# Summing the scan's outputs on TensorE: six of 24 adds per chunk leave GpSimd, and two scaling passes change slot

## The edit

The first three products of a chunk are written into the accumulators themselves (`ya` is now three tiles of 512 columns: two for A units and one for B units), so they need no add. Units 3 to 20 are added as before, each to accumulator u mod 3. The last three products are not added on POOL: PE sums, with identity matmuls in float32 into the PSUM banks of `y_a` and `y_b` (`G`), the skip term (`xc` times a diagonal matrix of `D_param`), the three accumulators, and the last three products. `mixer_out` multiplies that sum by `zs`, which stays in SBUF. `y_init`, `zs_copy` and `y1_copy` go; `xc_copy` goes to other PSUM banks (`cv`, that is `F[0:2]`), and `turn1` waits until `ut` has read it; `split_r` moves to PSUM. `scale_x` moves from slots 0 and 1 to 9 and 10 of the same body.

```diff
-A_RING, H_RING, Y_RING, B_RING, G_RING = 3, 3, 2, 2, 2
+A_RING, H_RING, Y_RING, B_RING, G_RING = 3, 3, 3, 2, 2
+N_ADD = NU - 6
...
-ACT_AT = dict(copy1=0, x_evac=2, conv_tanh=3, scale_x=(0, 1), ...
+Y_AT = dict(skip=21, sums=22, last_pair=23)
+ACT_AT = dict(copy1=0, x_evac=2, conv_tanh=3, scale_x=(9, 10), ...
...
-        ya = [sb(f"ya{i}", [P, 2 * CH]) for i in range(2)]
-        yb = sb("yb", [P, HALF])
+        ya = sb("ya", [P, 3, CH])
...
             def turn1(c):
-                turn(c, 0, [])
+                turn(c, 0, [(s_ut_ready, c)])
...
             def in_z(c):
-                wait(pe, s_ut_ready, c)
+                wait(pe, s_yg_ready, 2 * (c - 1))
...
+            y_a, y_b = G[0], G[1][:, 0:HALF]
+            def add_up(sums, stop=False):
+                for j, (dst, src) in enumerate(sums):
+                    last = mm(dst, ident[:], src, start=False, stop=stop and j == len(sums) - 1, skip_group_check=True)
+                return last
+            def y_skip(c, par, post):
+                if post:
+                    pe.wait_ge(s_eg_ready, c * EX)
...
+                mm(y_a, d_diag[:, 0, :], xc[par][:, A], start=True, stop=False, skip_group_check=True)
+                mm(y_b, d_diag[:, 1, :], xc[par][:, B], start=True, stop=False, skip_group_check=True)
+            def y_sums(c):
+                pe.wait_ge(s_y_added, (c + 1) * N_ADD)
+                add_up([(y_a, ya[:, 0, :]), (y_a, ya[:, 1, :]), (y_b, ya[:, 2, 0:HALF]), (y_b, ya[:, 2, HALF:])])
+            def y_last_pair(c):
+                pe.wait_ge(s_hc_ready, (c + 1) * NU - 1)
+                add_up([(y_a, hc[0]), (y_a, hc[1])], stop=True)
+            def y_last(c):
+                pe.wait_ge(s_hc_ready, (c + 1) * NU)
+                add_up([(y_b, hc[2][:, 0:HALF]), (y_b, hc[2][:, HALF:])], stop=True).then_inc(s_y_done, 1)
...
             def misc(slot, i, par, post, pre):
                 if pre and slot == PE_AT["turn1"]:
                     turn1(i + 1)
+                if post and slot == 0:
+                    y_last(i - 1)
...
                         misc(slot, i, par, post, pre)
+                    if u == Y_AT["skip"]:
+                        y_skip(i, par, post)
+                    if u == Y_AT["sums"]:
+                        y_sums(i)
+                    if u == Y_AT["last_pair"]:
+                        y_last_pair(i)
...
             c = n_chunks - 1
+            y_last(c)
             out_proj(c, 0)
...
-            def y_init(c, par):
...
-            def xc_copy(c, par, post):
-                act.wait_ge(s_zs_ready, c + 1)
-                if post:
-                    act.wait_ge(s_eg_ready, (c - 1) * EX)
-                f(zh, xc[par][:], ACT.Copy).then_inc(s_xc_copied, 1)
-            def zs_copy(c, par, post, pre):
...
-            def y1_copy(c, par):
...
+            def xc_copy(c, par, home):
+                act.wait_ge(s_xc_ready, c + 1)
+                if home is cv:
+                    act.wait_ge(s_h0_ready, c + 2)
+                else:
+                    act.wait_ge(s_zs_ready, c + 1)
+                f(home, xc[par][:], ACT.Copy).then_inc(s_xc_copied, 1)
...
             def mixer_out(c, par):
-                dve.wait_ge(s_y_added, (c + 1) * NU)
-                dve.wait_ge(s_zs_copied, c + 1)
-                v.tensor_tensor(yg[:, A], ya[par][:, A], zh[:, A], ALU.mult).then_inc(s_yg_ready, 1)
-                dve.wait_ge(s_y1_copied, c + 1)
-                v.tensor_tensor(yb[:], ya[par][:, CH:CH + HALF], G[1][:, HALF:2 * HALF], ALU.add).then_inc(s_yb_ready, 1)
-                dve.wait_ge(s_yb_ready, c + 1)
-                v.tensor_tensor(yg[:, B], yb[:], zh[:, B], ALU.mult).then_inc(s_yg_ready, 1)
+                dve.wait_ge(s_y_done, c + 1)
+                v.tensor_tensor(yg[:, A], zs[par][:, A], G[0], ALU.mult).then_inc(s_yg_ready, 1)
+                v.tensor_tensor(yg[:, B], zs[par][:, B], G[1][:, 0:HALF], ALU.mult).then_inc(s_yg_ready, 1)
...
             in_peak_local()
+            for part in range(2):
+                last = v.tensor_scalar(d_diag[:, part, :], ident[:], col(cols, "D_param", part), None, ALU.mult)
+            last.then_inc(s_d_diag, 1)
...
-                wait(pool, s_y_added, c * NU + u - Y_RING + 1)
-                g.tensor_tensor(hc[u % Y_RING], hs[u % H_RING], cg[slot][:, j, :], ALU.mult).then_inc(s_hc_ready, 1)
-            def add_y(c, par, u):
+                if u < 6:
+                    wait(pool, s_y_done, c)
+                else:
+                    pool.wait_ge(s_y_added, c * N_ADD + u - 5)
+                dst = ya[:, u, :] if u < 3 else hc[j]
+                g.tensor_tensor(dst, hs[u % H_RING], cg[slot][:, j, :], ALU.mult).then_inc(s_hc_ready, 1)
+            def add_y(c, u):
+                j = u % 3
                 pool.wait_ge(s_hc_ready, c * NU + u + 1)
-                if u == 0:
-                    pool.wait_ge(s_y_init, c + 1)
-                wait(pool, s_y_added, c * NU + u)
-                dst = ya[par][:, 0:CH] if UNITS[u][0] == "A" else ya[par][:, CH:2 * CH]
-                g.tensor_tensor(dst, dst, hc[u % Y_RING], ALU.add).then_inc(s_y_added, 1)
+                if u >= 6:
+                    pool.wait_ge(s_y_added, c * N_ADD + u - 5)
+                g.tensor_tensor(ya[:, j, :], ya[:, j, :], hc[j], ALU.add).then_inc(s_y_added, 1)
...
                     times_c(i, u)
-                    add_y(i, par, u)
+                    if 3 <= u < NU - 3:
+                        add_y(i, u)
```

More of the change, by code:

```diff
@@ L74 @@
              turn_cw=11, embed=(19, 20))
-ACT_AT = dict(copy1=0, x_evac=2, conv_tanh=3, scale_x=(0, 1), xc_high=4, z_evac=5, norm_apply2=5, copy2=7, gate_tanh=8, scores=9,
-              delta_evac=8, bc_high=7, bc_mid=8, y_init=11, cw_rows=11, lift_x=(11, 12), shift_x=(13, 14), y1_copy=0, xc_copy=21, residual=3, finish=23, zs_copy=23, relu=18, abs=19,
+Y_AT = dict(skip=21, sums=22, last_pair=23)
+ACT_AT = dict(copy1=0, x_evac=2, conv_tanh=3, scale_x=(9, 10), xc_high=4, z_evac=5, norm_apply2=5, copy2=7, gate_tanh=8, scores=9,
+              delta_evac=8, bc_high=7, bc_mid=8, cw_rows=11, lift_x=(11, 12), shift_x=(13, 14), xc_copy=21, residual=3, finish=23, relu=18, abs=19,
               exp=20, ln=20, norm_apply1=22)
@@ L165, in build @@
         bc = [sb(f"bc{i}", [96, CH], BF16) for i in range(2)]
-        split_r = sb("split_r", [64, CH])
         c_rows = sb("c_rows", [2 * N, CH])
@@ L174, in build @@
             ("decay", A_RING), ("hs", H_RING), ("hc", Y_RING)))
+        d_diag = sb("d_diag", [P, 2, P])
         work = sb("work", [P, 9, CH])
@@ L314, in build @@
         s_y_added = sem("y_added")
-        s_yb_ready = sem("yb_ready")
-        s_y_init = sem("y_init")
+        s_d_diag = sem("d_diag")
+        s_y_done = sem("y_done")
         s_yg_ready = sem("yg_ready")
@@ L609, in delta_bc @@
                         pe.wait_ge(s_h1_ready, c - 1)
-                    wait(pe, s_bc_r, c)
+                    wait(pe, s_bc_ready, c)
                     first_rows(*of_bc)
@@ L636, in spread @@
                 last.then_inc(s_b_spread, 1)
+            y_a, y_b = G[0], G[1][:, 0:HALF]
[7 more added lines that the diff above has]
+                else:
+                    pe.wait_ge(s_w2_ready, 1)
+                    pe.wait_ge(s_zs_ready, 2)
+                    pe.wait_ge(s_d_diag, 1)
+                mm(y_a, d_diag[:, 0, :], xc[par][:, A], start=True, stop=False, skip_group_check=True)
[9 more added lines that the diff above has]
+                add_up([(y_b, hc[2][:, 0:HALF]), (y_b, hc[2][:, HALF:])], stop=True).then_inc(s_y_done, 1)
             def add_tokens(src):
@@ L697, in expert_up @@
                     pe.wait_ge(s_h0_ready, c + 3)
+                    pe.wait_ge(s_ut_ready, c + 2)
                 if k == 0:
@@ L949, in bc_middle @@
                 act.wait_ge(s_bc_r, c + 1)
-                f(bc[par][0:64, :], split_r[:], ACT.Copy).then_inc(s_bc_mid, 1)
+                f(bc[par][0:64, :], F[2][0:64, :], ACT.Copy).then_inc(s_bc_mid, 1)
             def decays(c, par, u):
@@ L1007, in misc @@
                     x_evac(i + 1)
-                if post and slot == ACT_AT["y1_copy"]:
-                    y1_copy(i - 1, 1 - par)
                 if pre and slot == ACT_AT["xc_copy"]:
-                    xc_copy(i + 1, 1 - par, post)
-                if slot == ACT_AT["zs_copy"]:
-                    zs_copy(i, par, post, pre)
+                    xc_copy(i + 1, 1 - par, cv)
                 if post and slot == ACT_AT["residual"]:
@@ L1039, in misc @@
                     copy_cw(i - 1)
-                if pre and slot == ACT_AT["y_init"]:
-                    y_init(i + 1, 1 - par)
                 for k in range(EX):
@@ L1101, in _ @@
                 softplus(0, step)
-            xc_copy(0, 0, False)
+            xc_copy(0, 0, zh)
             shift_x(1, 0)
@@ L1105, in _ @@
             decays(0, 0, 0)
-            y_init(0, 0)
```

(5 more changed lines are left out.)

28 lines of the change are left out of this document (8 added, 20 removed).

## The program it belongs to

```
A = -exp(A_log)
def step(h, (dt, b_t, c_t, x_t)):
    A_bar = exp(dt[:, :, None] * A[None, :, :])
    h = A_bar * h + dt[:, :, None] * b_t[:, None, :] * x_t[:, :, None]
    y_t = sum(h * c_t[:, None, :], axis=-1)
y = ys + x_conv * D_param
y = y * silu(z)
mixer_out = einsum('bld,ed->ble', y, out_w) + out_b
```

## Where the time went without the edit

| | |
|---|---|
| median of 3 runs | 843.79 us (842.14 to 845.73) |
| the profiled execution | 842.0 us; span 840.2 us; mean granted clock 0.811 of full speed |
| busy | PE 569.8, DVE 625.8, ACT 503.1, POOL 650.2 us |
| POOL products `hc` (L1573) | 192, mean 1,326 ns |
| DVE scans (L1233) | 192, mean 1,220 ns |
| ACT `scale_x` (L814) | 18, mean 1,662 ns |

### Profiler output for the unedited kernel

How to read it: one execution, slowest core, us unless ns; L and a number is a source line. 1 busy time by engine, 2 the same in 40 slices (tenths; PEclk the granted TensorE clock), 3 DMA queues, 4 the chain that set the end, 5 groups by cost and what they waited for, 6 DMA issues and landing times.

```text
span 840.2 us, 10974 instructions
## 1 busy us (share of the span) xinstructions
PE 569.8 (68%) x2922; PEld 324.9 (39%) x2922; DVE 625.8 (74%) x991; ACT 503.1 (60%) x767; POOL 650.2 (77%) x547
## 2 busy tenths in 40 slices
PE   2425513068967698658957895779577957895597
PEld 2103101034544265325633563345334534353255
DVE  5525897478788888888888888888888887786042
ACT  3396748286568666786577647774786574432221
POOL 0106669878998989898998898989988999998113
PEclk9655655577997899799968997899889985798589
DMA  9223214212723254233532363233223413341021
GB/s 342 89 81 115 80 42 150 75 39 85 247 78 96 83 190 138 86 93 123 174 106 67 123 200 97 82 128 125 74 74 121 139 60 114 114 141 33 0 76 45
DMA packets 42908, 90.77 MB, mean 108 GB/s; under 512 B 5568, under 2 KB 28480, under 8 KB 41568
## 3 DMA queue, kind: packets, MB, share of 16 engines
q1 hardware_dynamic: 42848, 90.18, 32.6%
HBM read 85.57 MB, written 3.54 MB: 106 GB/s over the span
## 4 chain that ended last, share of the span: by engine, by line
issue 37%; POOL 33%; PE 13%; DVE 7%; ACT 6%; POOLq 1%; DMA 1%; SPq 1%; DVEq 0%; ACTq 0%
POOL hc L1573 16%; POOL ya L1582 8%; POOL work L1593 5%; PE pf L722 3%; PE pf L531 2%; POOL h0b L1563 2%; PE pf L568 2%; PE pg L531 2%; DVE stats L1149 1%; PE pf L656 1%; ACT xs L814 1%; DVE h L1141 1%; PE pf L654 1%; DVE hs L1233 1%; DMA xs<-in_x_dram 1%
## 5 line engine op out<-in xcount | busy, mean ns | idle before, releaser
L1573 POOL TENSOR_TENSOR hc<-hs,cg 128x512 f32<-128x512 f32 x192 | 254.6, 1326 | 86.0 <-DVE hs L1233 80.8
L1233 DVE TENSOR_TENSOR_SCAN hs<-decay,pb 128x512 f32<-128x512 f32 x192 | 234.3, 1220 | 46.8 <-ACT decay L961 16.0
L1582 POOL TENSOR_TENSOR ya<-ya,hc 128x512 f32<-128x512 f32 x192 | 243.4, 1268 | 15.5 <-POOL hc L1573 0.7
L630 PE MATMUL pb<-bc,sel 96*128 96x512 bf16 x128 | 58.8, 460 | 107.7 <-DVE hs L1233 101.7
L722 PE MATMUL pf<-w,work 128*128 128x192 f32 x576 | 112.0, 339 | 13.6 <-POOL work L1593 13.1
L722 PEld LDWEIGHTS pf<-w,work 128*128 128x128 f32 x576 | 96.9, 195 | 33.2 <-POOL work L1593 30.3
L1593 POOL TENSOR_TENSOR work<-work,cwg 128x512 f32<-128x512 f32 x64 | 81.1, 1268 | 32.6 <-DMA cwg<-cw_home 17.8
L961 ACT ACTIVATE decay<-dt,a_neg 128x504 f32<-128x504 f32 x128 | 89.9, 705 | 19.5 <-DVE hs L1233 9.9
L1225 DVE TENSOR_TENSOR pb<-pb,ut 128x512 f32<-128x512 f32 x128 | 87.7, 685 | 12.4 <-PE pb L630 8.0
L1001 ACT ACTIVATE work<-pf,half_unscale 128x512 f32<-128x512 f32 x40 | 27.4, 684 | 70.4 <-PE pf L531 70.4
L531 PE MATMUL pf<-x_parts,w_hi 128*128 128x512 f16 x240 | 68.3, 395 | 0.7 <-DVE work L1314 0.7
(11 more groups left out here) (200 smaller groups left out, 1133.1 us busy)
## 6 DMA issues: line engine op xcount, KB each, us to landing
cg<-c_home SPq DMA_DIRECT2D x64, 512.0 KB, 3.7
cg<-c_home SPq DMA_DIRECT2D x128, 128.0 KB, 3.9
cwg<-cw_home SPq DMA_DIRECT2D x32, 512.0 KB, 4.5
xs<-in_x_dram SPq DMA_DIRECT2D x8, 1536.0 KB, 7.6
out_dram<-h SPq DMA_DIRECT2D x8, 384.0 KB, 2.7
...
```

The source lines that it names most:

```text
L630: last = mm(dst[:], sel[:, n, :], bc[par][:, :], start=True, stop=True)
L1233: v.tensor_tensor_scan(hs[u % H_RING], decay[u % A_RING], b[:], 0.0, ALU.mult, ALU.add).then_inc(s_h_ready, 1)
L1573: g.tensor_tensor(hc[u % Y_RING], hs[u % H_RING], cg[slot][:, j, :], ALU.mult).then_inc(s_hc_ready, 1)
L1582: g.tensor_tensor(dst, dst, hc[u % Y_RING], ALU.add).then_inc(s_y_added, 1)
```

## Timing with the edit

Faster: a run takes 3.0% less time than it did.

| | before | after |
| --- | --- | --- |
| time, median of 4 runs, us | 844.01 (842.14 to 845.73) | 818.85 (815.96 to 820.06) |
| ratio, 95% interval | | 0.970 (0.966 to 0.973) |
| profiled execution, span, us | 840.2 | 814.2 |
| mean granted clock of TensorE | 0.811 | 0.872 |

The change made the kernel 25 us faster. The forecast was 823 (811 to 838). The profiled executions (842.0 and 815.96 us) lie at the lower end of their runs, so the 26.0 us between their spans stand for the 25.2 between the medians.

What follows compares the result with a forecast made beforehand. Bound at chunk boundaries: two chains side by side, DVE's own work and PE-ACT-DVE. Gains of 13.1 (boundaries), 2.0 (last chunk) and 5.5 us (tail) sum to 20.6, so 823 us median, range 811 to 838.

Steps and rivals of the forecast that it cites:

- Adds worth nothing at the middle boundaries: POOL waits for DVE around middle chunk boundaries anyway, so six fewer adds per chunk gain nothing there.
- At the end of the first body: Three POOL adds before a late decay: 3.8 us gain, counted only in the rival "held everywhere".
- held everywhere: Rival, chance 0.25: the clock never falls at a boundary, the first body's end gains too; 26.2 us, 818 median.
- Waits removed at the boundaries: Mixer work 2.9, y1_copy wait 2.1, decay wait 3.5 and cv waits 6.1 go: 14.6 us, of which 90%, 13.1, taken.
- `conv_gate` cannot pass the residual: At the boundaries, DVE's gain counts only if ACT's residual comes earlier too; 3.1 us earlier expected with the clock up.
- Clock: PE's y sums fill its idle gaps, keeping the clock at 1.00 from slot 21 to out_proj at most boundaries.
- mixer_out never waits for PE: At the boundaries, mixer_out's new wait for PE's y_last ends about 431.3 warm, before DVE arrives at 432.28.
- scale_x for nothing in slots 9 and 10: scale_x's two 1.67 us fit ACT's 3.76 us wait there: cost 0, bounds 0 to 3.3 us a chunk.
- Last chunk and tail: Boundary to chunk 7 gains 2.0 us from the h1 wait; the tail gains 5.5 us warm, 0 cold.
- POOL is the bound: Rival, chance 0.05: the removed POOL adds count in full, 61 us, giving 783.
- slower: Rival, chance 0.05: at the lower clock the sums stop PE's queue, delaying five boundaries by 4.5 us each; 865.
- Cold: Rival, chance 0.18 (a third of it no change): the clock falls all the same; 5.4 us gained, 838.

Runs made afterwards that it cites:

- b_noadds: Kernel before with the adds of units 0 to 2 and 21 to 23 cut to 4 of 512 columns; ratio 0.990, 8.5 us faster.
- a_adds: Changed kernel with six full adds per chunk put back on POOL, into a scratch tile; ratio to the kernel before 0.977.
- b_three: Kernel before with unread PE filler in slots 21 to 23, scale_x in slots 9 and 10, and six adds cut to 4 columns; ratio 0.973.
- b_fill_scale: Kernel before with unread PE filler matmuls in slots 21 to 23 and scale_x in slots 9 and 10; ratio 0.992, 6.7 us faster.
- b_scale: Kernel before with only scale_x moved from slots 0 and 1 to 9 and 10; ratio 0.999.
- a_warm: Changed kernel with unread filler matmuls in PE's other gaps (slot 5, last chunk and tail); ratio to the kernel before 0.969.
- a_ylast: Changed kernel with y_last ahead of turn1 on PE instead of behind it; ratio to the kernel before 0.976.
- b_fill: Kernel before with 13 unread filler matmuls on PE in slots 21 to 23 of chunks 1 to 7; ratio 0.997, 2.4 us faster.
- a_scale01: Changed kernel with scale_x put back to slots 0 and 1; ratio to the kernel before 0.976.

## Review

### Why the prediction was right or wrong

**Adds worth nothing at the middle boundaries:** right (b_noadds; a_adds, where an add took 1.04 us on POOL, some 50 us in all; and at equal clock b_three and b_fill_scale both take 18.6 us there). **At the end of the first body** it was wrong: POOL's three adds stand ahead of the norm there, and I had counted that only in the rival "held everywhere" (3.8 us). b_noadds measures 3.1 and a_adds 4.3; in the change itself the new wait for `y_last` took 2.98 back. **At the last boundary** it was wrong too, and there I had not seen it at all: 2.1 us by b_noadds beside b_scale, 1.7 by a_adds. This is the step that failed. In the profiled execution the forecast of 20.6 us was 5.4 short of the 26.0. By where its terms lie, it was 1.7 short at boundary 1 (5.2 against 0.9 x 3.9), 1.1 at boundaries 2 to 6 (9.55 against 0.9 x 9.4), 0.95 ahead of chunk 1 (1.72 against 0.9 x 0.86, a `cv` wait inside chunk 0 that I had counted among the boundaries') and 2.6 behind unit 6 of chunks 1 to 6; and it was 1.0 too high for the last chunk and the tail (6.9 against 7.5 and 0.4 of `yb`).

**Waits removed at the boundaries:** at boundaries 2 to 6 I had listed 7.3 us of DVE's waits and 2.1 of its work; its waits there fell by 7.0 (10.2 to 3.2) and its work by 2.6. Of the `cv` waits 1.0 stayed and 1.1 of the new wait for PE came, and other small waits made up for it. That `conv_gate` cannot pass the residual was right too: the residual comes earlier against `embed_out` by 1.91 us in the mean of the five (22.81 to 20.90), and `conv_gate` by the same. I had 3.1: part of `turn1` ran at the lower clock.

**Clock:** "1.00 from slot 21 to `out_proj`" was wrong. It fell in slots 22 and 23 at five of the six boundaries behind the first (the pair took 2.6 to 3.1 us there instead of 1.9), but rose again before `in_x` or `out_proj`. That it would be up there held at all of them, more than the nine tenths that I had taken. Where it fell, it cost some 1.5 us at two boundaries: 19.7 us to chunks 4 and 6, with the pair at 2.94 and 3.05 us, and 18.1 to chunk 2, with the pair at 1.98. In a_warm it is the same (19.7 us at the one, 18.1 at the other two, with the pair at 3.11, 1.98 and 1.98). To chunks 3 and 5 a slow pair cost nothing in the changed kernel: DVE stands still for some 2 us there in any case, where the loop over two bodies starts its next pass, and did so in the kernel before (4.1 us in 2 cases). The Trainium skill, "TensorE: Matmul & The Clock Gate", section "HAM oscillation — how this bites in real kernels", has idle gaps take the clock down. The fall in the kernel before, behind 4.33 us without work, agrees; the fall here, behind a stretch in which PE worked 0.44 of 2.00 us with no gap longer than 1.59, goes with it only in part. The last boundary before and in b_noadds shows nearly the same gaps with either level behind them. By that rule alone I would have said 818, which is the time that came (818.85), but not for its reason: the gaps were filled and the clock fell all the same.

**mixer_out never waits for PE:** wrong in three of seven boundaries and the tail. At boundary 1 `y_last` stands behind a late `turn1`, 2.98 us, between chunks 3 and 4 and 5 and 6 0.5 to 0.6 us. What it costs is less than what the other order costs (a_ylast).

**scale_x for nothing in slots 9 and 10:** right as far as seen: the stretch behind unit 12 changed by 1 us over six chunks.

**Last chunk and tail:** predicted 2.0 + 5.5, measured 3.4 + 3.5. That the 2.0 came near is luck: I had put it all down to `out_proj`'s clock, which gives 0.8 by b_scale and b_fill; the adds, which I had at nothing, give 2.1, and some 0.5 is left for the shorter mixer. In the tail `out_proj` at the full clock was right (4.2 instead of 7.6 us). But the skip term ran at the lower clock ahead of unit 23's spread (1.91 us for its first two records, 743.20), DVE waited 1.01 us for that spread, and the last scan came 7.45 us behind unit 20's instead of 6.10. (In a_scale01 the same two records took 1.02 us, and the last scan came at 6.10.) From the last scan to the mixer 1.1 us were won, not 2.6.

**Not foreseen:** 3.6 us in units 6 to 12 and 1.7 us ahead of chunk 1. In units 6 to 12 DVE's named waits fell by 1.7 us in six chunks, mostly for the B and C rows from ACT; the other half and its cause stay open. In part it may be chance: the other variants of the changed kernel take 124.0 to 125.8 us there, not 122.7, and a_warm is as fast with 124.4. Of the 1.7 us, 0.9 lie in units 0 to 6 of the first chunk: it took 22.5 to 23.1 us in every kernel with `scale_x` in slots 9 and 10, and 23.8 or 23.9 in every one without.

**Rivals.** "POOL is the bound" is out by a_adds; "slower" by DVE's waits: a spread behind the sums held DVE up by 1.62 us at boundary 1 and by 1.01 in the last chunk, and at no other boundary, as the waits at the starts of chunks 3 and 5 are the kernel before's too. "Cold" is out by `in_x`, at the full clock at all five boundaries. "Held everywhere" had the gain at the end of the first body and the full clock for `in_x`, but not the fall ahead of it. Not one cause made the gain: `scale_x` alone 0.9 us, the filled gap alone 2.4, fewer adds alone 8.5, the three together 23. The sums in PSUM do the last two at once.
